# Shifted attention: the output bias added to the residual in the first head, and the last head's residual sums on GpSimd in pieces of one tile

### What does this kernel compute?

```python
def _L1_attn_ref(x, wq, bq, wk, bk, wv, bv, gq, gk, w_mix, wo, bo):
    q = _rmsnorm(x @ wq.T + bq, gq).reshape(B, L, H, D)      # H = 16, D = 128
    k = _rmsnorm(x @ wk.T + bk, gk).reshape(B, L, H, D)
    v = (x @ wv.T + bv).reshape(B, L, H, D)
    k_sh, v_sh = k[:, idx], v[:, idx]                        # 16 shifts of the sequence
    ...
    attn = jax.nn.softmax(mixed, axis=-1)
    out = jnp.einsum('blhs,bslhd->blhd', attn, v_sh).reshape(B, L, H * D)
    return out @ wo.T + bo

x = x + ga * _L1_attn_ref(h, ...)
h = _layernorm(x, axis=-1) * (1 + cb) + sb
x = x + gb * _L1_ffn_ref(h, ...)
```

### Which lines change?

The four calls of `add_bias` move from the last head into the first, one behind each unit's other GpSimd work. `add_bias` and both halves of `residual` work on one 128x256 tile an instruction in place of 128x1024.

```diff
@@ -1965,25 +1965,26 @@
                 pool.tensor_tensor(wol[:], oland[:], woh[:].bitcast(F32), ALU.subtract).then_inc(s_wo, 1)
             if b == B - 2 and not is_last(h, N):
                 stage(h + 1)
+            if isinstance(h, int) and h == 0:
+                add_bias(b)
             if is_last(h, N):
                 if b == 0:
                     pool.memset(g["sqacc"][:], 0.0).then_inc(s_zsq, 1)
-                for i in ((0,), (1, 2), (3,), ())[b]:
-                    add_bias(i)
-                if b:
+                else:
                     residual(b - 1)
 
         def add_bias(b):
-            t = slice(b * T, (b + 1) * T)
-            pool.tensor_tensor(x[:, t, :], x[:, t, :], bcast(BR[:, 4, b, :], 1, T), ALU.add).then_inc(s_xb, 1)
+            for t in range(b * T, (b + 1) * T):
+                pool.tensor_tensor(x[:, t, :], x[:, t, :], BR[:, 4, b, :], ALU.add).then_inc(s_xb, 1)
 
         def residual(b):
-            t = slice(b * T, (b + 1) * T)
             reach(pool, s_acc, 2 * (4 * (N - 1) + b + 1))
-            pool.tensor_tensor(acc[:, t, :], acc[:, t, :], bcast(BR[:, 3, b, :], 1, T), ALU.mult).then_inc(s_xg, 1)
-            pool.wait_ge(s_xg, b + 1)
-            pool.wait_ge(s_xb, b + 1)
-            pool.tensor_tensor(x[:, t, :], x[:, t, :], acc[:, t, :], ALU.add).then_inc(s_xx, 1)
+            for t in range(b * T, (b + 1) * T):
+                pool.tensor_tensor(acc[:, t, :], acc[:, t, :], BR[:, 3, b, :], ALU.mult).then_inc(s_xg, 1)
+            for t in range(b * T, (b + 1) * T):
+                pool.wait_ge(s_xg, t + 1)
+                pool.wait_ge(s_xb, t + 1)
+                pool.tensor_tensor(x[:, t, :], x[:, t, :], acc[:, t, :], ALU.add).then_inc(s_xx, 1)
```

### What does the profiler show before the change?

How to read it: one execution, slowest core, us unless ns; L and a number is a source line. 1 busy time by engine, 2 the same in 40 slices (tenths; PEclk the granted TensorE clock), 3 DMA queues, 4 the chain that set the end, 5 groups by cost and what they waited for, 6 DMA issues and landing times. The chain is left out here.

```text
span 1768.7 us, 38277 instructions
## 1 busy us (share of the span) xinstructions
PE 1649.2 (93%) x13186; PEld 1426.2 (81%) x13186; DVE 1124.5 (64%) x2920; ACT 751.9 (43%) x1617; POOL 732.5 (41%) x667
## 2 busy tenths in 40 slices
PE   4799999999999999968679999999999999997897
PEld 1599999999999999954558888888888888886686
DVE  4456666566566665574746666666666666667776
ACT  3343334343434344343524444444444444443654
POOL 2255555555555555652532222222222222227454
PEclk8799999999999999989889999999999999998898
DMA  4200000000000000020001111111111111110001
GB/s 159 113 21 20 19 19 19 19 19 19 19 19 19 19 19 19 4 67 1 20 19 44 44 43 43 43 43 43 43 43 43 43 43 43 43 32 19 0 13 36
DMA packets 41828, 60.20 MB, mean 34 GB/s; under 512 B 6025, under 2 KB 32429, under 8 KB 41521
## 3 DMA queue, kind: packets, MB, share of 16 engines
q1 hardware_dynamic: 41776, 59.54, 11.4%
HBM read 40.64 MB, written 2.10 MB: 24 GB/s over the span
## 5 line engine op out<-in xcount | busy, mean ns | idle before, releaser
L1944 POOL TENSOR_TENSOR c_v<-c_v_raw,c_wv_and_bv 128x512 f32<-128x512 f32 x64 | 81.1, 1267 | 485.7 <-ACT c_v_raw L1773 485.6
L1791 ACT ACTIVATE c_probs<-c_masked_scores,c_minus_max_scaled,rrms 128x256 f32<-128x256 f32 x256 | 151.0, 591 | 105.1 <-DVE c_minus_max_scaled L1894 105.1
L1880 DVE TENSOR_TENSOR c_attnT_lo<-c_ps,c_attnT_hi 128x512 fp32r<-128x512 f32 x64 | 44.3, 692 | 194.5 <-ACT c_attnT_hi L1807 194.5
L103 PE MATMUL a_ps<-a_w_hi,hTh 128*128 128x256 f32 x512 | 149.8, 293 | 8.3 <-POOL a_w_lo L718 8.3
L105 PE MATMUL a_ps<-a_w_hi,hTl 128*128 128x256 f32 x512 | 142.9, 279 | 0.0
L104 PE MATMUL a_ps<-a_w_lo,hTh 128*128 128x256 f32 x512 | 142.9, 279 | 0.0
L643 DVE TENSOR_TENSOR a_k<-a_ps,a_sig_kv 128x512 f32<-128x512 f32 x64 | 44.3, 692 | 148.4 <-ACT a_sig_kv L597 148.4
L597 ACT ACTIVATE a_sig_kv<-a_ps 128x512 f32<-128x512 f32 x128 | 76.6, 598 | 131.4 <-PE a_ps L105 131.4
L1681 PE MATMUL c_ps<-c_kT_wrapped,c_qT 128*64 128x256 f32 x1024 | 125.8, 388 | 1.4 <-DVE c_kT_wrapped L1847 1.4
L1669 PE MATMUL c_ps<-c_wv_and_bv,hTf 128*128 128x128 f32 x1024 | 126.2, 277 | 0.0
L1669 PEld LDWEIGHTS c_ps<-c_wv_and_bv,hTf 128*128 128x128 f32 x1024 | 120.8, 194 | 0.0
(11 more groups left out here) (344 smaller groups left out, 5059.7 us busy)
## 6 DMA issues: line engine op xcount, KB each, us to landing
w_landing<-in_w SPq DMA_DIRECT2D x16, 512.0 KB, 3.1
c_v_from_half<-c_v SPq DMA_DIRECT2D x64, 128.0 KB, 2.2
then_keys_norm_and_first<-in_w SPq DMA_DIRECT2D x16, 384.0 KB, 3.0
c_v_from_half<-c_v SPq DMA_DIRECT2D x64, 96.0 KB, 2.2
then_keys_norm_and_first<-in_wqk SPq DMA_DIRECT2D x2, 2056.0 KB, 9.9
BR<-in_wmod SPq DMA_DIRECT2D x2, 1536.0 KB, 9.7
then_keys_norm_and_first<-in_w_ffn SPq DMA_DIRECT2D x16, 192.0 KB, 2.4
wo_landing<-in_wo SPq DMA_DIRECT2D x16, 128.5 KB, 2.1
```

The source lines that it names most:

```text
L103: pe.matmul(out, lh, rh, start=start, stop=False)
L1791: act.activation(pr[:, t, :], Sm[:, t, :], ACT.Exp, bias=nmq[:, t:t + 1], scale=rr[:, 2, b * T + t:b * T + t + 1], accum_out=den[:, b % 2, ...
L1944: pool.tensor_tensor(v[:, b % 2], v0[:], bcast(wvb[:, D:D + P], 1, T), ALU.add).then_inc(s_v, 1)
```

### What were the times without the change?

| | |
|---|---|
| median of 3 runs | 1771.01 us (1770.38 to 1772.39) |
| the profiled execution | 1770.73 us, span 1768.7 us |
| TensorE busy (matmul) | 1649.2 us, 93% |
| VectorE busy | 1124.5 us, 64% |
| ScalarE busy | 751.9 us, 43% |
| GpSimd busy | 732.5 us, 41% |

### Did it help?

About level: a run takes 0.22% less time than it did.

The changed kernel took 1768.03 us (median of 22 runs, 1765.82 to 1769.45) beside 1771.39 us for the kernel before (22 runs): a ratio of 0.9978 with a 95% interval of 0.9971 to 0.9984, so 2.8 to 5.1 us less.

The account below looks back on a forecast made before the run. TensorE was taken to set the pace in normal heads, but not the last; after the change GpSimd's chain would end the block. 1771.0 - 4.5 (block end) + 0.4 (holds, next block's start) = 1766.9 us, range 1764.8 to 1769.8.

Parts of the forecast that it names:

- VectorE and TensorE done 6 us earlier: Last head: with the bias sums gone, both engines finish some 6 us earlier, VectorE at about 1625 instead of 1631.55.
- the idle of 4.43 us: Last head, batch 2's attention product: TensorE idles behind a scaling held 2.34 us; most of the idle and slow matmuls go.
- GpSimd takes over as last, and the block ends 4.5 us earlier: Block end: GpSimd's chain loses 3.5 us, gains 1.4 and ends near 1627.0, so the block ends 4.5 us earlier, not 6.
- No cost in the first head, where TensorE has slack: First head: short holds of up to 0.7 us where TensorE has slack, sharing a 0.4 us allowance with the next block's start.
- 0.4 us lost at the start of the next block: Next block: longer TensorE idle ahead, first transposes perhaps at half clock; 0.4 us set against this and first-head holds together.
- 1.4 us on GpSimd's chain: Last head: 128x256 pieces take 2.76 us a batch in place of 2.42; four of those in the chain add 1.4 us.

### Why was the prediction right, and what it left out?

**The cause.** The kernel gained because GpSimd's four long bias sums (128x1024, 2.4 us each) left the last head. There they, and the residual sums that they pushed back, held small VectorE instructions on which TensorE waits. In batch 2 of that head three were held before: the 128x2 product of the maxima by the second of two bias sums; a 128x6 scaling by the residual's sum of 128x1024 (they start at 1608.61 and 1608.57 us and end together, 2.34 us for an instruction that takes 0.17 us alone); and the ternary comparison by the v sum. Lines of the kernel before for the first and the third:

```profile
1601.38 4.75 POOL L1978 TENSOR_TENSOR x<-x,BR 128x1024 f32<-128x1024 f32 x2
...
1604.52 1.62 DVE L1894 TENSOR_TENSOR c_minus_max_scaled<-c_minus_max,rrms 128x2 f32<-128x2 f32 x1
...
1610.99 1.28 POOL L1944 TENSOR_TENSOR c_v<-c_v_raw,c_wv_and_bv 128x512 f32<-128x512 f32 x1
...
1611.19 1.50 DVE L1874 TENSOR_TENSOR c_t_magnitudes<-c_t_magnitudes,c_t_thresholds 128x384 bf16<-128x384 bf16 x1
```

Unheld, the product takes 0.16 us and the comparison 0.56 us. All that the held instructions of this batch took beyond their time alone adds up to 4.7 us, and TensorE idled 4.43 us; the scaling alone is about half of it. In the changed kernel the holds of this batch add up to 0.4 us, the scaling takes 0.17 us, the comparison (1610.21) is over before the v sum begins (1613.31), and TensorE idles 0.20 us. The other kernels fall in line: holds of 1.8 us and 1.55 us of idle with only the move, 2.2 and 1.98 with only the pieces, 2.4 and 2.19 with one long sum put back. Behind the long idle TensorE also ran near half clock: from the attention product to the first matmul of the output projection it took 5.88 us before (1615.17 to 1621.05) and 3.41 us after (1613.26 to 1616.67), 2.5 us less.

With only the move, all instructions at their old size, the kernel was as fast (ratio to the kernel before 0.9975, 0.9966 to 0.9985) as with the whole change (0.9978, 0.9971 to 0.9984); with only the pieces it gained nothing (0.9996, 0.9987 to 1.0005). One long sum put back into the changed kernel made a 0.17 us scaling take 2.17 us, ending with the sum to within 0.03 us. The Trainium skill, in "SBUF — State Buffer", section "Who interferes with whom", calls this an exclusive lock: an instruction of VectorE in a two-port mode, or one with two SBUF inputs beside a GpSimd instruction that reads SBUF, waits for the whole of it. The traces here agree as far as they go: the small scalings from SBUF to SBUF and the products of two SBUF operands stretched; the 128x512 bias of q out of PSUM (0.71 us, from 1612.70 before) did not, though a bias sum ran on GpSimd from 1612.24 to 1614.89, and neither did a 128x4 reciprocal (0.17 us, from 1620.43 in the changed kernel) beside a GpSimd product that ran from 1620.04 to 1620.97.

**VectorE and TensorE done 6 us earlier: held.** Counted from a common mark, the start of GpSimd's v sum of the last head's batch 1, VectorE's last sums ended 42.1 us in before and 35.8 us after, 6.3 us earlier, and TensorE's last matmul was 6.3 us earlier too. The forecast read the idle of 4.43 us off the one held scaling; that was too narrow, as all three holds made it, but the change took all three away.

**GpSimd takes over as last, and the block ends 4.5 us earlier: held.** GpSimd's chain from its last v sum to its end took 18.05 us before and was forecast at 15.95 (a bias sum and a wait gone, the pieces longer than the whole instructions); it measured 16.01 (1613.31 to 1629.32). The next block started 4.6 us earlier from the mark. Leaving the last eight pieces out moved that start by another 1.75 us, to 1.09 us behind VectorE's end, which shows that GpSimd had set it.

**No cost in the first head, where TensorE has slack: held.** From the v sum of batch 1 to that of the second head's batch 1 the trace has 44.01 us before and 44.03 us after, with sixteen pieces more on GpSimd; they stand where it had idled 6 to 10 us at a time, and two products of the maxima took 0.59 and 0.51 us there in place of 0.16. With the bias sums in this head at their full length the products were held for up to 2.18 us and the stretch took 44.44 us (one profiled execution), so here the pieces may have saved some 0.4 us.

**0.4 us lost at the start of the next block: held in sum.** TensorE's idle ahead of that block grew from 2.62 to 4.35 us, and its 48 transposes took 5.26 us in place of 4.33; the granted clock was 0.50 from the first on. Lines of the kernel before, of the changed one, and two with only the move:

```profile
1632.92 4.33 PE L2056 MATMUL e_ps<-e_identity_bf,then_keys_norm_and_first 128*128 128x128 bf16 x48 [2.62 <-DVE e_identity_bf L2236]
...
1630.73 5.26 PE L2057 MATMUL e_ps<-e_identity_bf,then_keys_norm_and_first 128*128 128x128 bf16 x48 [4.35 <-DVE e_identity_bf L2237]
...
1631.81 2.85 PE L2056 MATMUL e_ps<-e_identity_bf,then_keys_norm_and_first 128*128 128x128 bf16 x48 [2.63 <-DVE e_identity_bf L2236]
1637.24 1.97 PE L2067 MATMUL e_ps<-const,acc 128*128 128x128 f32 x8 [2.58 <-ACT acc L2149]
```

From the block's start to `hTl`, the low halves of its input that the first projection waits for, it was 8.8 us before and 9.2 us after. But the idle alone doesn't fix this: with only the move TensorE idled 2.63 us, its transposes kept the full clock and took 2.85 us, and the next eight transposes, behind another idle of 2.58 us, took 1.97 us in place of 1.09. That stretch came to 9.7 us.

**What was left out: the pieces don't only cost.** The forecast charged them 1.4 us on GpSimd's chain in the last head and credited VectorE's 6 us to the move alone, of which 4.5 came with only the move. The 1.4 us holds for GpSimd, but by itself it would have made the move alone 1.4 us faster than the whole change, and it was not: the next block started 38.8 us behind the mark with the move alone and 38.6 us with both. In long form the residual sums hold VectorE's 128x2 products of the maxima, by 1.6 us in batch 2 and 0.9 us in batch 3, and TensorE idles 1.55 us in batch 2; VectorE then ends the block. The pieces take 1.9 us off VectorE's chain and put 1.4 us on GpSimd's, and the later of the two ends barely moves. That the forecast came out without this term is because with the pieces in, GpSimd is the last one, and its chain was forecast right.

The predicted time, 1766.9 us, lies 1.1 us under the measured 1768.03; the forecast gain was 4.1 us, and the measured one is 2.8 to 5.1. By the traces, the low halves that the next block's first projection waits for came 4.2 us earlier from the mark, which lies inside that. What stays open is where single executions differ ahead of the change: the mark itself fell anywhere from 1589.4 to 1592.8 us in the six profiled kernels. The changed kernel's was 2.4 us later than the kernel before's; 1.0 of that was there at a GpSimd memset 63 us into the span (62.56 before, 63.52 after), far ahead of the changed code. If it were so in every execution only about 1.8 of the 4.2 us would be left, less than the 2.8 to 5.1 measured over 22 runs each, so it is not the rule; its reason is not shown.

### What carries over to other kernels?

When a tiny VectorE instruction shows ten times its usual duration, look for a GpSimd instruction that ends at the same stamp, and add up all such holds between two waits of TensorE: here they came to TensorE's idle within 0.3 us. Moving the long ones to a stretch where GpSimd idles and nothing waits was here worth the whole gain. Cutting them up bounded each hold at the length of a piece but lengthened GpSimd's chain, by 14% (2.76 for 2.42 us a batch); without the move it gained nothing, as GpSimd then was the last one at the barrier. Before valuing the removal of a stall, write down when each engine reaches the next barrier: of the 6.3 us taken off VectorE's chain 4.6 us reached the barrier, because GpSimd had been only 2.5 us short of being the last and its own chain shrank by just 2.1 us.

### What did the runs show of the hardware?

- A GpSimd instruction that only writes did not hold VectorE. In the changed kernel the 128x2 product of the maxima ran in the middle of a GpSimd memset and took its usual time (0.16 us), while a piece of the residual stretched the same product to 0.55 us. The Trainium skill says this in the section named above: a VectorE instruction with two SBUF inputs contends with a GpSimd instruction that reads SBUF, not with one that only writes. The trace agrees.

```profile
1593.71 1.81 POOL L1972 MEMSET sqacc<- 128x2048 f32 x1
...
1595.05 0.16 DVE L1894 TENSOR_TENSOR c_minus_max_scaled<-c_minus_max,rrms 128x2 f32<-128x2 f32 x1
...
1606.56 2.84 POOL L1987 TENSOR_TENSOR x<-x,acc 128x256 f32<-128x256 f32 x4
...
1606.78 0.55 DVE L1894 TENSOR_TENSOR c_minus_max_scaled<-c_minus_max,rrms 128x2 f32<-128x2 f32 x1
```

- The two engines took turns: with the bias sums left in the last head and cut into pieces, GpSimd issued them without a gap, and each held VectorE instruction got in at the end of the piece in flight and was not passed over for a second one (0.54, 0.65 and 0.65 us beside pieces 0.69 us apart).
- GpSimd seems to be held as well: the bias sum that started under VectorE's comparison (1612.24 us, before) took 2.65 us where the others took 2.38 to 2.41, and with only the pieces the four that met the comparison took 3.10 us where others took 2.76 to 2.83. No run tests this by itself.
- A piece of 128x256 shows 0.73 us, but in a row they start 0.69 us apart. The Trainium skill, "Perfetto Trace Analysis", section "GPSIMD Engine Instruction", advises timing GpSimd by the spacing of starts; the forecast of GpSimd's chain that used 0.69 came within 0.1 us of the chain measured.
- The first VectorE instruction behind the barrier came 1.09 to 1.13 us behind the last of VectorE and GpSimd in all six kernels.
- The length of TensorE's idle at the barrier did not fix the clock behind it: with 2.6 us of idle the 48 transposes took 4.33, 4.48 and 4.42 us in three kernels and 2.85 us in a fourth, one profiled execution of each.
